# A decoder layer with its first key stack split over two queues, norms signalled tile by tile, and a finer, separate schedule for the halves of the last batch

## The edit

- Each slot has 8 steps in place of 4. Most places move to twice their step; a few are moved besides (the stores of the output by a slot).
- The last batch's halves read their places from tables of their own (`PE_TAIL`, `ACT_TAIL`, `DVE_TAIL`, `POOL_TAIL`, `SP_TAIL`, `TAIL_MAX`, `TAIL_SCORES`). The second half starts 8 steps, one slot, behind the first. In those tables all experts' gate and up matmuls stand earlier against the turn of the routing weights.
- The first group's last three key transfers are issued by SyncE instead of ScalarE. SyncE issues the second group's stacks only once all 18 transfers of the first group have landed. The decay table (768 KB) is loaded ahead of the stacks instead of behind them.
- ScalarE signals each normalised row tile, and TensorE's transpose of a tile waits for that tile alone, not for all four (or two).

```diff
@@ -42,45 +42,62 @@
 GROUPS = [(half, e) for half in range(2) for e in range(2)]
 NG = len(GROUPS)
 SLOTS = 3 * NG
-STEPS = 4
+STEPS = 8
 TPG = len(PIECES)
 TILES = TPG * NG
 
 
 
 TAIL = B - 1
-LAG = 2
...
-PE_AT = dict(values=(1, 2, 3), turn={0: (11, 0), 1: (2, 0), 2: (5, 0), 3: (8, 0)}, tail=(7, 3), front=(5, 1),
-             project=(5, 2), v=(6, 0), context=(4, 0), bias=(4, 2), context_kv=(4, 3), last=(0, 1), heads=(0, 3),
-             at=(1, 2), out=(2, 0), c_norm=(3, 2), c_queries=(4, 0), c_turn=(7, 1),
-             c_values=[(9, 1), (9, 3), (10, 1), (11, 1)], c_tail=[(11, 2), (11, 3)], e_in=(13, 0), logits=(13, 2),
-             e_turn=(14, 2), wt=[(15, 2), (16, 0), (16, 1), (16, 3)],
-             expert=[(14, 2), (15, 1), (15, 3), (16, 1), (16, 3)], y=[(16, 0), (16, 1), (16, 3), (17, 1), (17, 1)])
...
+PE_AT = dict(values=(2, 4, 6), turn={0: (11, 0), 1: (2, 0), 2: (5, 0), 3: (8, 0)}, tail=(7, 6), front=(5, 2),
+             project=(5, 4), v=(6, 0), context=(4, 0), bias=(4, 4), context_kv=(4, 6), last=(0, 2), heads=(0, 6),
+             at=(1, 4), out=(2, 0), c_norm=(3, 4), c_queries=(4, 0), c_turn=(7, 2),
+             c_values=[(9, 2), (9, 6), (10, 2), (11, 2)], c_tail=[(11, 4), (11, 6)], e_in=(13, 0), logits=(13, 4),
+             e_turn=(14, 4), wt=[(15, 4), (16, 0), (16, 2), (16, 6)],
+             expert=[(14, 4), (15, 2), (15, 6), (16, 2), (16, 6)], y=[(16, 0), (16, 2), (16, 6), (17, 2), (17, 2)])
...
+TAIL_MAX = [(5, 4), (5, 6), (6, 0), (6, 2), (6, 2), (6, 4)]
+TAIL_SCORES = [(8, 0), (8, 4), (8, 4), (8, 6), (9, 0), (9, 2), (10, 0), (10, 4)]
+PE_TAIL = dict(last=(0, 2), heads=(0, 6), at=(1, 4), out=(2, 0), c_norm=(3, 2), c_queries=(3, 6), c_turn=(7, 0),
+               c_values=[(9, 0), (9, 4), (10, 0), (11, 0)], c_tail=[(11, 2), (11, 4)], e_in=(12, 6), logits=(13, 6),
+               e_turn=(15, 0), wt=[(16, 6), (17, 2), (17, 4), (18, 0)],
+               expert=[(13, 6), (14, 4), (15, 0), (15, 4), (16, 0)], y=[(17, 6), (18, 0), (18, 4), (18, 4), (19, 0)])
+ACT_TAIL = dict(last=(0, 4), at=(1, 4), c_norm=(3, 0), c_front=(3, 2), c_queries=(3, 6), c_turn=(7, 0),
+                c_out=[(9, 6), (11, 0)], e_norm=(12, 4), e_in=(13, 0), logits=(13, 4), e_turn=(15, 0),
+                expert=[(14, 0), (14, 6), (15, 2), (15, 6), (16, 2)])
+DVE_TAIL = dict(heads=(1, 2), result=(2, 2), c_project=(4, 0), c_tail=[(11, 6), (12, 0)], routing=(13, 2),
+                combine=(13, 6), expert=[(14, 0), (14, 6), (15, 2), (15, 6), (16, 2)],
+                wt=[(17, 0), (17, 2), (17, 4), (18, 0)], y=(19, 0))
+POOL_TAIL = dict(c_norm=(2, 2), c_split=(6, 6), e_norm=(12, 4), e_split=(13, 4))
+SP_TAIL = dict(queries=(3, 2), c_rows=(6, 6), store=(18, 4))
+DECAY_AT = {3: (1, 0), 7: (1, 6)}
...
@@ -109,7 +126,9 @@
 
 def s_tiles(i, j):
     tiles = set_tiles(i)
-    return tiles[j:j + 1] if i % 3 < 2 else tiles if j == 0 else ()
+    if i % 3 < 2:
+        return tiles[j // 2:j // 2 + 1] if j % 2 == 0 else ()
+    return tiles if j == 0 else ()
 
 
 def maxima(i, j):
@@ -146,11 +165,11 @@
 
 
 def x_max_at(u):
-    return X_MAX[0::2] if in_two(u) else X_MAX
+    return TAIL_MAX if in_two(u) else X_MAX
 
 
 def x_scores_at(u):
-    return X_SCORES[0::2] if in_two(u) else X_SCORES
+    return TAIL_SCORES if in_two(u) else X_SCORES
 
 
 def x_halves(u):
@@ -158,11 +177,20 @@
 
 
 def run_slots(slot):
     for s in range(B):
         for i in range(SLOTS):
-            slot(i, s=s, us=[(i + SLOTS * n, (s - 1 - n, 0)) for n in range(min(s, 2))])
-    for i in range(2 * SLOTS):
-        slot(i, us=[(i, (TAIL, 0)), (i - LAG, (TAIL, 1)), (i + SLOTS, (TAIL - 1, 0))])
+            slot(i, s=s, us=[(-STEPS * SLOTS * n, 0, (s - 1 - n, 0)) for n in range(min(s, 2))])
+    for i in range(3 * SLOTS):
+        slot(i, us=[(0, 0, (TAIL, 0)), (LAG, 0, (TAIL, 1)),
+                    (LAG_BEFORE - STEPS * SLOTS, STEPS * SLOTS, (TAIL - 1, 0))])
+def places(i, j, us):
+    for start, first, u in us:
+        step = STEPS * i + j - start
+        if step >= first:
+            yield divmod(step, STEPS), u
 
 
 class Ring:
@@ -385,6 +413,15 @@
 
         cbs, xas = (cb, m), (xa, sa)
 
+        def first_key_rows(eng, i):
+            eng.wait_ge(first_out[1][i], 16)
+            for s in range(NPART):
+                row = DK * (NPART * s + (i - s) % NPART)
+                hs = heads(*GROUPS[0])
+                eng.dma_start(Ks[row:row + DK, hs, :], k_scr[i].rearrange("(d h) t -> d h t", h=H)[:, hs, :])\
+                   .then_inc(group_in[0], 16)
         block = ctx.enter_context(nc.Block())
 
         @block.tensor
@@ -397,15 +434,16 @@
                 pe.wait_ge(ring.freed(key), n)
                 return ring.bank(key)
 
-            def turn(ps, src):
+            def turn(ps, src, ready=None):
                 for t in range(NT):
+                    if ready:
+                        pe.wait_ge(*ready(t))
                     last = pe.transpose(ps[:, P * t:P * t + P], src(t), id_f[:, :])
                 return last
 
             def s_front(b):
-                pe.wait_ge(s_xn, b + 1)
                 ps = use(m, ("xnT", b))
-                turn(ps, lambda t: xn[:, t, :]).then_inc(m_ready, 1)
+                turn(ps, lambda t: xn[:, t, :], lambda t: (s_xn, NT * b + t + 1)).then_inc(m_ready, 1)
 
             def s_project(b):
                 pe.wait_ge(m.freed(("xnT", b)), m.emptied(("xnT", b)))
@@ -477,8 +515,10 @@
                 ps = use(cb, ("tail", b))
                 turn(ps, lambda t: Nh[:, 0, P * t:P * t + P]).then_inc(c_ready, 1)
 
-            def turn_unit(u, ps, src):
-                for t in tiles_of(u):
+            def turn_unit(u, ps, src, ready=None):
+                for i, t in enumerate(tiles_of(u)):
+                    if ready:
+                        pe.wait_ge(*ready(i))
                     last = pe.transpose(ps[:, P * t:P * t + P], src(t), id_f[:, :])
                 return last
 
@@ -528,9 +568,8 @@
 
             def c_norm(u):
                 r = cbs[u[1]]
-                pe.wait_ge(x_xn[u[1]], 2 * nth(u) + 1)
                 ps = use(r, ("xn2T", u))
-                turn_unit(u, ps, lambda t: xn2[:, t, :]).then_inc(r.ready, 1)
+                turn_unit(u, ps, lambda t: xn2[:, t, :], lambda i: (x_xn[u[1]], 2 * NT * nth(u) + i + 1)).then_inc(r.ready, 1)
 
             def c_queries(u):
                 r = cbs[u[1]]
@@ -608,12 +647,12 @@
 
             def experts_in(u):
                 r = cbs[u[1]]
-                pe.wait_ge(x_xn[u[1]], 2 * nth(u) + 2)
                 if u[0] == 0:
                     pe.wait_ge(ffn_in, 16 * 5)
                     pe.wait_ge(consts, 2)
                 ps = use(r, ("xeT", u))
-                turn_unit(u, ps, lambda t: xe[:, t, :]).then_inc(r.ready, 1)
+                done = 2 * NT * nth(u) + len(tiles_of(u))
+                turn_unit(u, ps, lambda t: xe[:, t, :], lambda i: (x_xn[u[1]], done + i + 1)).then_inc(r.ready, 1)
 
             def logits(u):
                 r = cbs[u[1]]
@@ -695,48 +734,48 @@
                             if at_ == PE_AT["context_kv"]:
                                 context_keys()
                                 context_values()
-                    for iu, u in us:
-                        at_ = (iu, j)
+                    for now, u in places(i, j, us):
+                        table = PE_TAIL if in_two(u) else PE_AT
                         for n, place in enumerate(x_max_at(u)):
-                            if at_ == place:
+                            if now == place:
                                 c_max(u, n)
-                        for v, place in enumerate(PE_AT["c_values"]):
-                            if at_ == place:
+                        for v, place in enumerate(table["c_values"]):
+                            if now == place:
                                 c_values(u, v)
                         for t, place in enumerate(x_scores_at(u)):
-                            if at_ == place:
+                            if now == place:
                                 c_score(u, t)
-                        if at_ == PE_AT["last"] and not u[1]:
...
@@ -794,9 +833,11 @@
                         sp.dma_start(*stack_cols(Qs, q_scr, DK * (NPART * s + i), DK * i, DK, hs))\
                           .then_inc(group_in[0], 16)
 
+                first_key_rows(sp, NPART - 1)
             def group_stacks(grp):
-                for part in first_out[0] + first_out[1]:
-                    sp.wait_ge(part, 16)
+                sp.wait_ge(group_in[0], 16 * 2 * NPART * NPART)
                 hs = heads(*GROUPS[grp])
                 for s in range(NPART):
                     sp.dma_start(*stack_cols(Qs, q_scr, DK * NPART * s, 0, DK * NPART, hs)).then_inc(group_in[grp], 16)
@@ -820,7 +861,7 @@
             def load_x(b):
                 if b > 1:
                     sp.wait_ge(xb_done, b - 1)
-                    sp.wait_ge(s_xn, b - 1)
+                    sp.wait_ge(s_xn, NT * (b - 1))
```

(103 more changed lines are left out.)

59 lines of the change are left out of this document (29 added, 30 removed), and 6 rows, old and new, of the table MAX_AT.

## What the kernel has to compute

```python
def reference(x, ctx, mask, ...):
    # causal self-attention, 16 heads of 8, with a power-law decay added to the scores
    x = x + attn(layernorm(x), Wq, bq, Wk, bk, Wv, bv, Wo, bo)
    # cross-attention to 77 context rows per batch, masked
    x = x + xattn(layernorm(x), ctx, ctx, mask, ...)
    # 8 routed experts (top 2 of a sigmoid gate, normalised, times 2.5) and a shared one
    x = x + ffn(layernorm(x), gate_weight, w_gate, w_up, w_down, ws_gate, ws_up, ws_down)
    return x
# attn:  softmax(q @ k.T / sqrt(8) + mask(i, j)) @ v, mask = -inf for j > i, else -0.25 * log(max(i - j, 1))
# ffn:   sum over experts of combine[t, e] * (silu(x @ wg.T) * (x @ wu.T)) @ wd.T
```

## Where the time went without the edit

| | before |
|---|---|
| median of 3 runs | 495.88 us (493.72 to 497.27) |
| the profiled execution | 497.95 us, span 496.2 us |
| mean granted TensorE clock | 0.876 |
| busy: PE, DVE, ACT, POOL | 339.7, 268.0, 198.6, 233.5 us |
| PE busy, granted clock, 0 to 30 us | 7.93 us, 0.80 |
| PE busy, granted clock, 210 to 300 us | 71.70 us, 0.94 |
| PE busy, granted clock, 420 to 440 us | 8.70 us, 0.78 |
| PE busy, granted clock, 440 to 460 us | 14.34 us, 0.84 |
| PE busy, granted clock, 460 to 480 us | 14.53 us, 0.61 |

### Profiler output for the unedited kernel

One profiled execution on the slowest core, in us unless ns is written; L12 is line 12 of the kernel. 1 busy time (PEld: TensorE's weight loads), 2 busy tenths in 40 slices (PEclk: granted clock), 3 DMA queues, 4 the chain that ended last, 5 costly groups with the idle time before them and its releaser, 6 DMA issues.

```text
span 496.2 us, 6852 instructions
## 1 busy us (share of the span) xinstructions
PE 339.7 (68%) x2307; PEld 172.1 (35%) x2338; DVE 268.0 (54%) x650; ACT 198.6 (40%) x387; POOL 233.5 (47%) x316
## 2 busy tenths in 40 slices
PE   2257678377766788676787977777767567456685
PEld 1113243123324323343353333334522334332363
DVE  4255648256637754577567637675741356521464
ACT  2103455145551576344344754452368222125210
POOL 7544776677762755464156556632666311001100
PEclk9756989799978999789898997999999759859589
DMA  1595106405052403100524013005000001320000
GB/s 50 132 148 135 65 22 133 88 1 96 23 122 86 86 2 70 26 25 1 128 87 99 2 47 51 3 0 127 23 7 0 3 0 38 76 37 4 0 3 19
DMA packets 19845, 25.62 MB, mean 52 GB/s; under 512 B 2327, under 2 KB 18107, under 8 KB 18515
## 3 DMA queue, kind: packets, MB, share of 16 engines
q1 hardware_dynamic: 19019, 24.50, 22.4%
q10 hardware_dynamic: 792, 0.69, 0.5%
HBM read 18.65 MB, written 6.01 MB: 50 GB/s over the span
## 4 chain that ended last, share of the span: by engine, by line
PE 36%; DVE 21%; DMA 8%; issue 8%; ACT 7%; POOL 5%; SPq 1%; ACTq 0%; POOLq 0%; DVEq 0%
PE bank L393 32%; DVE mx L1330 6%; DMA Qx<-qx_scr 4%; DVE mxx L1444 4%; ACT Px L1172 2%; DMA Ks<-k_scr 2%; PE bank L482 2%; DMA qx_scr<-qx_part 1%; POOL Ps L958 1%; DVE Ps L1338 1%; POOL rstdx L934 1%; ACT xe L1139 1%; DVE ga L1525 1%; ACT th L1197 1%; PE bank L402 1%
## 5 line engine op out<-in xcount | busy, mean ns | idle before, releaser
L958 POOL TENSOR_TENSOR Ps<-Ps,dec 128x512 f32<-128x512 f32 x128 | 161.3, 1278 | 92.0 <-ACT Ps L1107 91.9
L1330 DVE TENSOR_REDUCE mx<-bank 128x1 f32<-128x384 f32 (+3 forms) x176 | 107.4, 636 | 81.5 <-PE bank L393 80.8
L1107 ACT ACTIVATE Ps<-bank 128x512 f32<-128x512 f32 x128 | 74.6, 594 | 93.8 <-PE bank L393 74.6
L393 PE MATMUL bank<-Ks,Qs 125*128 125x128 bf16 (+3 forms) x256 | 68.0, 328 | 8.0 <-DMA Ks<-k_scr 7.5
L393 PE MATMUL bank<-Qs,Ks 128*128 128x384 bf16 (+3 forms) x240 | 55.2, 307 | 20.2 <-DVE Ps L1338 18.3
L393 PE MATMUL bank<-diag_b,id_b 128*128 128x128 bf16 (+2 forms) x168 | 43.2, 257 | 33.7 <-DVE mx L1330 13.7
L393 PE MATMUL bank<-xeT,wgu_sb 128*128 128x512 f32 (+1 forms) x100 | 47.4, 593 | 9.7 <-DVE hm L1537 3.6
L393 PE MATMUL bank<-Ps,Vs 128*32 128x256 f32 (+3 forms) x512 | 48.0, 471 | 0.0
L393 PEld LDWEIGHTS bank<-diag_b,id_b 128*128 128x128 bf16 x176 | 17.6, 100 | 77.8 <-DVE mx L1330 36.8
L1172 ACT ACTIVATE Px<-bank 77x512 f32<-77x512 f32 x64 | 35.4, 589 | 22.0 <-PE bank L393 19.9
L1338 DVE TENSOR_TENSOR Ps<-bank,dec 128x512 f32<-128x512 f32 x32 | 22.0, 686 | 34.1 <-ACT bank L1111 33.3
(11 more groups left out here) (153 smaller groups left out, 438.4 us busy)
## 6 DMA issues: line engine op xcount, KB each, us to landing
Qs<-q_scr SPq DMA_DIRECT2D x21, 192.0 KB
Qx<-qx_scr SPq DMA_DIRECT2D x9, 384.0 KB
Ks<-k_scr SPq DMA_DIRECT2D x14, 128.0 KB
Ks<-k_scr SPq DMA_DIRECT2D x7, 192.0 KB
q_scr<-q_part SPq DMA_DIRECT2D x3, 384.0 KB, 2.5
k_scr<-k_part SPq DMA_DIRECT2D x3, 384.0 KB, 2.5
qx_scr<-qx_part SPq DMA_DIRECT2D x3, 384.0 KB, 2.5
Qx<-qx_scr SPq DMA_DIRECT2D x6, 192.0 KB
```

What stands on the lines that cost most here:

```text
L393: return pe.matmul(dst, lhsT, rhs, start=start, stop=stop, skip_group_check=True)
L958: pool.tensor_tensor(Ps[:, t % TPG, :], Ps[:, t % TPG, :], dec[:, kind_of(t), :], ALU.mult).then_inc(dec_pool, 1)
L1107: act.activation(Ps[:, t % TPG, :], sc.bank((b, t))[:, :], ACT.Exp, scale=SCALE)\
L1330: dve.tensor_reduce(mx[:, qt, g:g + k], m.bank(key)[:, 0:k * w_].rearrange("p (h k) -> p h k", k=w_), axis=AX_X, op=ALU.max, negate=True). ...
```

## A guess before measuring

The prediction took chains of waits, not an engine's work, to bound the kernel. Start 4, norms 1.5 and tail 8 made 13.5 us off 495.9; with a little lost to the new order, 483 us, range 476.5 to 490.

## On the chip

Run time went down by 4.3%.

The kernel took 474.39 us (median of 4 runs, 470.36 to 475.99) against 495.06 us before (median of 4 runs) on the same chip: ratio 0.9566, 95% interval 0.9494 to 0.9638, so about 21 us faster. The profiled execution took 475.11 us, its span is 473.3 us.

What follows compares the result with a forecast made beforehand.

Steps and rivals of the forecast that it cites:

- the tail's term: Last batch: halves one slot apart overlap their query round trips, experts move ahead of the routing weights; 8 us gained.
- The start: First group's key rows can land up to 5 us earlier, shortening TensorE's 12.0 us idle time; 4 us counted.
- the second group comes later, but TensorE first works through the first group's maxima: At the start: the second group's later arrival is met by TensorE's work on the first group; 4 us counted.
- The norms: Tile by tile, transposes overlap three quarters of four ScalarE passes, 1.2 us; most middle places hidden, 1.5 us counted.
- The strongest way to the other side: Second half's steps hold TensorE up by over 6.61 us and the start loses its 4 us; about 500 us, chance 0.03.
- The prediction's other half of this case: At the start: the second group's stack, held back, costs the start its 4 us again.

Runs made afterwards that it cites:

- one version with the new start, whose change lies in the last batch alone: Kernel after with the last batch's halves back at the ordinary places, still one slot apart: 488.87 us, ratio 0.9815 to the kernel before.
- one version with the new hand-over: Kernel after with the last batch's halves at the ordinary places, still one slot apart: 488.87 us, ratio 0.9815 to the kernel before.
- the version with the pauses: Kernel after with only the halves' feed-forward back at the ordinary places, halves one slot apart: 485.08 us, ratio 0.9766 to the kernel before.

## Afterwards

### Why the prediction was wrong: the direction held, the tail was undersized and the start brought nothing measurable

Foreseen were 483 us and 13.5 us of gain (4 at the start, 1.5 by the norms, 8 in the tail); measured were 474.4 us and 21 us. "The tail" is the stretch behind batch 2's cross-attention, in which only the two halves of the last batch and the feed-forward of batch 2 are left.

**What made the kernel faster** is the last batch's schedule: with the two halves put back at two slots' distance and at the ordinary places, the kernel took 490.6 us instead of 474.4, which is 16 of the 21 us. It is neither the distance (alone: 488.9 us) nor the places (alone: 486.8 us) but both together. The largest single piece is the feed-forward's places: put back alone, with the halves one slot apart, they cost 10.7 us (485.1 us). With the new places, both halves' experts run as two chains in turn on the same three engines, and TensorE issues most gate and up matmuls ahead of the matmuls that need the routing weights; ScalarE's last tanh pass starts 12.5 us after the first, against 22.2 us with the ordinary places. TensorE's clock belongs to this: the same 118 matmuls behind the second half's cross-attention kept it busy for 21.4 us at a mean granted clock of 0.88, and for 27.5 us at 0.69 with the ordinary places. How much would be left at an equal clock no run shows.

**The step that failed is the size of the tail's term, and in it the feed-forward, which got no price of its own.** The prediction built the term from the round trips of the query parts through DRAM: the second half's left 13.4 us behind the first half's, the two would overlap, the halves' remaining work would take some back, and with the experts moved ahead 8 us were counted. That part of the story came about. The parts leave 7.7 us apart, the second ones at 415.74 instead of 429.80 us. 5.7 us of that had been gained ahead of the tail, 8.4 us in it. The loss came too: from there to the second half's last reciprocal of the cross-attention it takes 27.6 instead of 23.2 us, so 4.0 us of the tail's gain are left at that point. The other 13.2 of its 17.1 us lie behind it, in the halves' feed-forward, which takes 27.3 instead of 40.4 us. With only the feed-forward's places put back it takes 38.3 us. The profile before had the sign of it: ScalarE idle 41.7 us ahead of 25 tanh passes, waiting for TensorE, 29.5 us of it from 390 us on, and TensorE's granted clock at 0.61 in 460 to 480 us.

**The start: the first group came earlier, but nothing measurable is left of it.** The prediction counted 4 us for key rows that land earlier. TensorE began the first group's maxima 3.8 us earlier, about 0.9 of it also with the start put back, by the earlier first norm. But with the start put back the kernel took 474.7 us, no longer than with it (the intervals are about 1%). The step "the second group comes later, but TensorE first works through the first group's maxima" left out a small load behind them: the 12 KB of the first group's rows of maxima, issued behind the stacks that were held back. TensorE waited 2.16 us for it, and its clock was still at 0.52 (mostly the lower level, 1.2 GHz) in 40 to 44 us, where the kernel with the old start had 0.95; at the second group's rows of maxima 0.2 of 2.9 us were left. This wait varies, though. The kernel before also had it (1.29 us), and one version with the new start, whose change lies in the last batch alone, had none: its clock was 1.00 in 40 to 44 us and it was 3.1 us ahead of the old start at 48 us. That lead was down to 0.4 us at 141 us, and its tail began at 380.9 us, against 381.3 us with the old start. So a pause of TensorE ate the lead in one trace, and something behind batch 1's key stack, before 141 us, ate it in the other; what it was is open. Whether the held-back stacks lengthen the pause is not shown, and that the pause keeps the clock low is read from the traces, not from a run of its own.

The Trainium skill, "TensorE: Matmul & The Clock Gate", section "Part 1: The HAM clock gate", says that the throttled state is the default and that activity releases it. The traces agree as to the release: TensorE is idle from 14.9 us on in the kernel after, the granted clock falls to 0.50 in that wait and comes back only when TensorE has worked on after its last pause. As to the default they don't bear it out: the granted clock is 1.00 in the first 7 us, before TensorE has done anything.

The wait for batch 1's key stack near 90 us doesn't explain the loss. TensorE waits for it in every version, 7.4 us in the kernel after and 8.2 us with the old start, but the wait doesn't grow for whoever comes earlier: TensorE came between 82.9 and 89.4 us and waited 7.4 to 9.5 us, so the stack itself landed earlier for the early ones.

**The norms: right mechanism, too small.** The prediction had the transposes start after the first of four ScalarE passes, priced that at 1.2 us where it shows and at 1.5 us in sum, and took most such places in the middle to be covered by other work. With the transposes made to wait for all tiles again the kernel took 477.9 us, 3.5 more by the medians, 5.0 more in the trace, all of it ahead of the tail and none in it. So the middle did not cover it. The lead is 2.3 us at 210 us and 4.5 us at 243 us; both lie outside the scatter of the six versions with the new hand-over. About 2.2 us of it, between 210 and 243 us, go with a lower granted clock (0.89 against 1.00 in 235 to 250 us) that one version with the new hand-over showed too, with the same delay. So the 3.5 us of the medians are the better figure, and how much of it would come again in another execution is open.

**The strongest way to the other side** was that the second half's steps, ahead of batch 2's experts, hold TensorE up by more than they save. A loss of this kind came, but a smaller one: 4.4 us from the second half's departure to its last reciprocal in the kernel measured. With the distance alone, 65.8 us passed from the departure to the end, against 63.8 us with the tail as before, so about half of the 3.9 us by which the parts left earlier was lost again. The prediction's other half of this case, that the held-back stacks cost the start its 4 us again, fits the start's time: no gain of it could be measured.

Together: by the medians 0.3 us for the start, 3.5 for the norms and 16.2 for the last batch make 20.0 of the 20.7 us. By the ratios, which allow for the different chips, it is 3.4 of 4.3%, and the rest is within the intervals. The places moved in the middle of the kernel were not put back by themselves. The misses did not all go one way: the start was priced 4 us too high, the norms 2 us and the tail 8 us too low, so the errors cancelled in part.

### What to carry to other kernels

When two half-units drain a pipeline with nothing behind them, look past the transfer round trips at the dependent chain that repeats per step (here matmul, tanh, two products, 2.6 to 3.0 us each time when a half was alone): ten such steps took 12.5 instead of 22.2 us once the two halves' steps ran interleaved, but only if their distance and their order in each engine's program are changed together; either alone gave less than half. Pauses seem to cost twice there, since the clock was lower for longer: TensorE's matmuls took up to 2.07 us for four in the version with the pauses and 1.03 to 1.13 us once its clock was up. Before counting a lead at the start, name the next loads that its consumer needs, small ones too, and ask whether they now leave later or behind more traffic; then ask where in the trace the lead would still be seen. A saved microsecond on an in-order engine in the middle of a kernel isn't hidden by that engine being 70% busy; look at which waits follow it.

### What the runs showed of the hardware that was not expected

After a pause of 2.16 us TensorE's granted clock was 0.52 over the next 4 us, and a 512-column bf16 matmul took 0.63 us; in a kernel without this pause the clock was 0.95 in the same stretch and the matmul took 0.38 us. The kernel with the pause had begun its maxima 2.9 us earlier (24.12 against 27.00 us), and of that 0.2 us were left at 51 us.

A store to DRAM of 192 KB took 2.05 us before and 2.04 us after. By the transfers that SyncE issued in the kernel after, stores of 128, 192 and 384 KB land a median of 1.8, 2.0 and 2.5 us after they are issued. A straight line through the three leaves an estimate of 1.4 to 1.5 us for a share that doesn't depend on the size. The Trainium skill, "DMA: Bandwidth & Descriptors", section "Anatomy of one DMA — SWDGE (gpsimd) path", puts that fixed share at about 2.0 us for a transfer that GpSimd issues; no run here has a store of that kind to compare.
